# One PSUM pool for score and maxima tiles, one exponential for two heads, and a third buffer of rows, in a fused attention and feed-forward kernel

**Profiler page.** The page is one execution under the profiler, slowest core; times in us unless marked ns, Lnnn a source line. Parts: engine busy times, 40 slices in busy tenths (PEclk is TensorE's granted clock), DMA queues, the critical chain, the costliest instruction groups (busy, mean ns, idle before and its releaser), DMA issues.

```text
span 1083.1 us, 18296 instructions
## 1 busy us (share of the span) xinstructions
PE 807.2 (75%) x7033; PEld 381.3 (35%) x7033; DVE 678.0 (63%) x1185; ACT 498.5 (46%) x992; POOL 195.9 (18%) x255
## 2 busy tenths in 40 slices
PE   4487789777576877777888767788877677877667
PEld 2143445333232432233434322434432233422135
DVE  6484563654688786667576657757567587576133
ACT  3234243334334566645353564544356545366621
POOL 8110500003000411112012041111205012111010
PEclk9689888889788798899897999988898899998788
DMA  2312220011210002000000021000000210000000
GB/s 64 112 31 56 80 79 27 20 31 31 89 29 18 16 16 89 20 27 16 15 16 13 5 75 29 20 12 16 15 17 1 89 30 16 15 16 16 21 1 20
DMA packets 45765, 35.44 MB, mean 33 GB/s; under 512 B 10952, under 2 KB 45424, under 8 KB 45552
## 3 DMA queue, kind: packets, MB, share of 16 engines
q1 hardware_dynamic: 43824, 33.73, 10.5%
q10 hardware_dynamic: 1856, 0.55, 0.3%
HBM read 23.37 MB, written 10.49 MB: 31 GB/s over the span
## 4 chain that ended last, share of the span: by engine, by line
PE 45%; DVE 26%; SPq 9%; ACT 9%; issue 5%; DMA 3%; POOL 2%; DVEq 0%; POOLq 0%; ACTq 0%
PE pv_bank L571 13%; DVE neg_max L1189 10%; SPq L1549 8%; PE score_bank L538 6%; ACT probs L973 5%; PE max_bank L509 4%; PE max_bank L789 4%; DVE neg_max_low_keys L1189 3%; PE max_bank L805 3%; PE max_bank L604 2%; DMA k_rows<-qk_parts 2%; PE max_bank L517 2%; PE max_bank L744 2%; DVE stats L1204 2%; PE score_bank L547 1%
## 5 line engine op out<-in xcount | busy, mean ns | idle before, releaser
L973 ACT ACTIVATE probs<-score_bank 128x512 f32<-128x512 f32 (+2 forms) x784 | 392.8, 551 | 398.2 <-PE score_bank L538 241.2
L1189 DVE TENSOR_REDUCE neg_max<-max_bank 128x4 f32<-128x1024 f32 (+3 forms) x256 | 269.1, 1071 | 179.0 <-PE max_bank L517 178.3
L509 PE MATMUL max_bank<-k_rows,q_rows 62*128 62x256 bf16 (+3 forms) x1024 | 150.2, 334 | 111.8 <-DVE neg_max L1189 46.3
L571 PE MATMUL pv_bank<-probs,v_all 128*9 128x512 f32 (+3 forms) x2112 | 214.1, 528 | 2.2 <-POOL probs L1608 2.2
L538 PE MATMUL score_bank<-q_rows,k_rows 64*128 64x512 bf16 (+3 forms) x1056 | 153.9, 330 | 82.6 <-ACT probs L973 67.2
L1608 POOL TENSOR_SCALAR_AFFINE_SELECT probs<-probs 128x512 f32<-128x512 f32 x128 | 83.7, 656 | 594.3 <-ACT probs L973 593.6
L1189 DVE TENSOR_REDUCE neg_max_low_keys<-max_bank 128x2 f32<-128x1024 f32 x128 | 153.5, 1220 | 47.3 <-PE max_bank L509 46.9
L509 PEld LDWEIGHTS max_bank<-k_rows,q_rows 62*128 62x128 bf16 x1024 | 44.5, 97 | 216.4 <-DVE neg_max L1189 71.8
L538 PEld LDWEIGHTS score_bank<-q_rows,k_rows 64*128 64x128 bf16 x1056 | 49.5, 97 | 177.9 <-ACT probs L973 111.0
L571 PEld LDWEIGHTS pv_bank<-probs,v_all 128*9 128x9 f32 x2112 | 47.6, 96 | 120.2 <-issue 83.9
L517 PE MATMUL max_bank<-causal_n,ident_by_half 64*128 64x128 bf16 (+2 forms) x768 | 55.9, 225 | 0.0
(11 more groups left out here) (215 smaller groups left out, 825.1 us busy)
## 6 DMA issues: line engine op xcount, KB each, us to landing
qk_parts<-qk_split SPq DMA_DIRECT2D x24, 384.0 KB, 3.3
q_rows<-qk_parts SPq DMA_DIRECT2D x96, 48.0 KB
k_rows<-qk_parts SPq DMA_DIRECT2D x96, 48.0 KB
q_rows<-qk_parts SPq DMA_DIRECT2D x96, 32.0 KB
k_rows<-qk_parts SPq DMA_DIRECT2D x96, 32.0 KB
q_rows<-qk_parts SPq DMA_DIRECT2D x96, 16.0 KB
k_rows<-qk_parts SPq DMA_DIRECT2D x96, 16.0 KB
q_rows<-neg_max_rows SPq DMA_DIRECT2D x96, 4.0 KB
```

The costliest lines, as they stand in the source:

```text
L509: mm = nc.tensor.matmul(bank[:, e, u, 0:nk], QA[g.par][rows, qb // HQ, i, qb % HQ * P:(qb % HQ + 1) * P], KA[g.par][rows, i, k0:k0 + nk], ...
L571: mm = nc.tensor.matmul(pv[j * VW:j * VW + HD + 1, at:at + nq], VALL[:, g.heads.start + j, kb, :], PR[:, j, own:own + nq], start=new, stop ...
L973: nc.scalar.activation(PR[:, heads[0]:heads[-1] + 1:2, own:own + nq], bank[:, 0:len(heads) * nq].rearrange("p (h q) -> p h q", h=len(heads ...
L1189: v.tensor_reduce(dst[:, :, pairs[0]:pairs[0] + ni, qb], src[:, :, :, 0:nk], AX.X, ALU.max, negate=True).then_inc(D_RING.empty, 1)
```

**Timings so far.**

- time, median of 3: 1081.91 us (1081.3 to 1085.59)
- profiled execution, its own time: 1084.85 us
- its span in the profile: 1083.1 us
- TensorE busy: 807.2 us (75%)
- VectorE busy: 678.0 us (63%)
- ScalarE busy: 498.5 us (46%)
- GpSimd busy: 195.9 us (18%)
- mean granted TensorE clock: 0.881

**Task.**

```python
def reference(x, ...):
    x = x + local_and_latent_attention(_layernorm(x))   # window 128, 16 heads of 8
    x = x + _L0_ffn_ref(_layernorm(x), ...)
    x = x + _L0_attn_b_ref(_layernorm(x), ...)          # attention over channels
    x = x + _L0_ffn_ref(_layernorm(x), ...)
    return x

def _L0_ffn_ref(x, n1_w, qkv_w, o_w, n2_w, gate_w, up_w, down_w):
    x = x + attn(rmsnorm(x, n1_w), qkv_w, o_w)          # below
    x = x + moe(rmsnorm(x, n2_w), gate_w, up_w, down_w)
    return x

def attn(x, qkv_w, o_w):
    b, s, d = x.shape
    hd = d // H
    qkv = (x @ qkv_w.T).reshape(b, s, 3, H, hd).transpose(2, 0, 3, 1, 4)
    q, k, v = (qkv[0], qkv[1], qkv[2])
    a = jnp.einsum('bhqd,bhkd->bhqk', q, k) * hd ** (-0.5)
    mask = jnp.triu(jnp.ones((s, s), dtype=bool), 1)
    a = jax.nn.softmax(jnp.where(mask, -1000000000.0, a), axis=-1)
    out = jnp.einsum('bhqk,bhkd->bhqd', a, v).transpose(0, 2, 1, 3).reshape(b, s, d)
    return out @ o_w.T
```

**Change tried.**

- Scores and maxima share one pool: three wide PSUM tensors of 1024 columns (two banks each) and one of 512. A wide tile takes the pair that was used longest ago, and TensorE waits for whatever read it last, VectorE or ScalarE. A narrow tile of the side work takes the single bank, or half of a pair when that one was used within the last three fills.
- The two heads of a score tile (upper and lower half of the array) lie in one pair, and one exponential covers both: 128 x 1024 elements in place of two of 128 x 512. There is one signal for the pair. In the local stage one such tile holds four heads.
- Rows of queries and keys have three buffers instead of two, and groups that don't open a batch are loaded two groups ahead.
- Probabilities have eight slots of 256 queries instead of six; in the causal stages the product with the values comes three tiles behind its scores instead of two.
- The queries and keys of a chunk are stored by one DMA in place of two; the full-precision copies of keys lie in idle tensors in place of one of their own; the spare rows of the added buffer are cleared by GpSimd at the start, in another order.

Left out of the diff: the calls of `fill` in the side work, which get `wide=True` where a tile needs more than 512 columns (the feed-forward's also `hold=1`), a wait that it adds between two Tanh, and the naming of the copies.

```diff
@@ -34,10 +34,12 @@
 PAIRS = BH // 2
 NEG = -1.0e30
 HSCALE = float(1.0 / np.sqrt(HD))
-MAX_RING, ST_RING = 2, 3
-SLOTS, SLOT = 6, 256
+WIDE_BANKS = 3
+ROWS_BEHIND = 2
+SLOTS, SLOT = 8, 256
 HQ = TPB // 2
-STORES = 2 * 16
+STORES = 16
+BUFFERS = 3
 LOADS = 2 * 2 * PARTS * 16
@@ -68,7 +70,7 @@
                 self.steps.append((m[0], m[1], m[2], m[3], n == 0, n == len(mine) - 1, m[4]))
         self.tiles = []
         for s in self.steps:
-            self.tiles.append([((0,), (1,)), ((2,), (3,))] if s[3] > 256 else [((0, 2), (1, 3))])
+            self.tiles.append([(0,), (1,)] if s[3] > 256 else [(0, 1)])
         self.maxes = []
         for qb in range(TPB):
             end = (qb + 1) * P
...
@@ -124,6 +126,48 @@
         self.due.append((self.filled, name))
 
 
+class Banks:
+
+
+
+
+    def __init__(self, wide, single):
+        self.wide, self.single = wide, single
+        self.user = {}
+        self.stamp = {}
+        self.now = 0
+        self.looping = False
+
+    def last(self, units):
+        return max(self.stamp.get(u, -9) for u in units)
+
+    def place(self, pe, ring, n, wide, hold):
+        pairs = [(2 * k, 2 * k + 1) for k in range(len(self.wide))]
+        alone = 2 * len(self.wide)
+        if wide:
+            units = min(pairs, key=self.last)
+            bank = self.wide[units[0] // 2][:, :]
+        else:
+            units = (alone,)
+            if self.looping and self.last(units) > self.now - 3:
+                units = min(pairs, key=self.last)[:1]
+            elif not self.looping:
+                units = min([(u,) for p in pairs for u in p] + [(alone,)], key=self.last)
+            u = units[0]
+            bank = self.single[:, :] if u == alone else self.wide[u // 2][:, u % 2 * 512:(u % 2 + 1) * 512]
+        need = {}
+        for u in units:
+            if u in self.user:
+                other, m = self.user[u]
+                need[other] = max(need.get(other, 0), m)
+            self.user[u] = (ring, n)
+            self.stamp[u] = self.now + hold
+        self.now += 1
+        for other, m in need.items():
+            pe.wait_ge(other.empty, m)
+        return bank
+
+
 class Ring(Turns):
@@ -133,25 +177,24 @@
         self.banks, self.full, self.empty = banks, full, empty
         self.taken = 0
         self.at = {}
-
-    def fill(self, pe, name, turn="side"):
-        n = self.filled
+        self.where = []
+
+    def fill(self, pe, name, turn="side", wide=False, hold=0):
         self.filled += 1
-        self.at.setdefault(name, []).append(n + 1)
+        self.at.setdefault(name, []).append(self.filled)
         self.names.append(name)
         self.turns.append(turn)
-        if n >= len(self.banks):
-            pe.wait_ge(self.empty, n - len(self.banks) + 1)
-        return self.banks[n % len(self.banks)]
+        self.where.append(self.banks.place(pe, self, self.filled, wide, hold))
+        return self.where[-1]
 
     def take(self, eng, name):
         assert self.names[self.taken] == name, (self.names[self.taken], name)
         self.taken += 1
         eng.wait_ge(self.full, self.taken)
-        return self.banks[(self.taken - 1) % len(self.banks)]
+        return self.where[self.taken - 1]
 
     def bank(self, name, n):
-        return self.banks[(self.at[name][n] - 1) % len(self.banks)]
+        return self.where[self.at[name][n] - 1]
 
     def wait_drained(self, eng, name, n=-1):
         eng.wait_ge(self.empty, self.at[name][n])
...
@@ -228,7 +271,7 @@
         for e in p.ring:
             at = g.n + begin + (end - begin) * done / p.max_columns
             if g.n == 0:
-                at = -1.0 if e == "a" or e < p.second + MAX_RING else LATE_AT * done / p.max_columns
+                at = -1.0 if e == "a" or e < p.second + ROWS_BEHIND else LATE_AT * done / p.max_columns
             events.append((at, len(events), g, e))
             if e != "a":
                 done += p.maxes[e][3] * len(p.maxes[e][1]) * 2
@@ -262,7 +305,7 @@
 
 def program(nc, ins, out):
     x_in = ins["L0_attn_a_x"]
-    scratch = nc.dram_tensor("qk_parts", [2, B, PARTS, HD, H, S], BF16, kind="Internal")
+    scratch = nc.dram_tensor("qk_parts", [B, 2, PARTS, HD, H, S], BF16, kind="Internal")
     with ExitStack() as ctx:
         def sb(name, shape, dt=F32):
             return ctx.enter_context(nc.sbuf_tensor(name, shape, dt))
@@ -273,8 +316,7 @@
         def sem(name):
             return ctx.enter_context(nc.semaphore(name))
 
-        mx = [pb(f"max_bank{i}", [P, 1024]) for i in range(MAX_RING)]
-        st = [pb(f"score_bank{i}", [P, 512]) for i in range(ST_RING)]
+        BANKS = Banks([pb(f"wide_bank{i}", [P, 1024]) for i in range(WIDE_BANKS)], pb("single_bank", [P, 512]))
         pv = pb("pv_bank", [P, 512])
 
         X = sb("x", [P, TILES, D])
@@ -283,9 +325,8 @@
         HT = sb("normed_t", [P, B * S])
         O = sb("attn_out", [P, TILES, D])
         QKP = [sb(f"qk_split{b}", [P, 2, PARTS, S], BF16) for b in range(B)]
-        k_full = sb("k_full", [P, S])
-        QA = [sb(f"q_rows{i}", [P, CPB, G // 2, CH], BF16) for i in range(2)]
-        KA = [sb(f"k_rows{i}", [P, G // 2, S], BF16) for i in range(2)]
+        QA = [sb(f"q_rows{i}", [P, CPB, G // 2, CH], BF16) for i in range(BUFFERS)]
+        KA = [sb(f"k_rows{i}", [P, G // 2, S], BF16) for i in range(BUFFERS)]
         VALL = sb("v_all", [P, B * H, TPB, HD + 1])
         PR = sb("probs", [P, G, SLOTS * SLOT])
         UT = sb("pv_t", [P, B * HG * S])
...
@@ -500,9 +542,9 @@
         def pe_max_tile(pe, g, n):
             qb, pairs, k0, nk, m = g.plan.maxes[n]
             if n in (0, g.plan.second):
-                pe.wait_ge(s_load[g.par][n > 0], (g.n // 2 + 1) * LOADS)
+                pe.wait_ge(s_load[g.par][n > 0], (g.n // BUFFERS + 1) * LOADS)
             mask = loc_n if g.plan.local else caus_n
-            bank = D_RING.fill(pe, "max", "core")[:, :].rearrange("p (e i k) -> p e i k", e=2, i=len(pairs))
+            bank = D_RING.fill(pe, "max", "core", wide=True).rearrange("p (e i k) -> p e i k", e=2, i=len(pairs))
             for u, i in enumerate(pairs):
                 for e in range(2):
                     rows = half_rows(e, TOP)
@@ -524,31 +566,27 @@
             rows = D_RING.fill(pe, f"rows{half}", "core")[:, :].bitcast(BF16)
             nc.tensor.transpose(rows[:, 0:P], nmax2[:, half, :], idb[:, :]).then_inc(D_RING.full, 1)
 
-        def pe_score_pair(pe, g, k, m):
+        def pe_score_tile(pe, g, k, m):
             c, kb, q0, nq, _, _, mask = g.plan.steps[k]
             if k in (0, g.plan.chunk) and m == 0:
                 pe.wait_ge(s_rows[k > 0], (g.n + 1) * 32)
-            tiles = g.plan.tiles[k][m]
+            pairs = g.plan.tiles[k][m]
             masks = mask is not None and g.plan.local
-            banks = [A_RING.fill(pe, f"score{g.n}.{k}", "core") for _ in tiles]
-            n = len(tiles[0])
-            for u in range(n):
+            bank = A_RING.fill(pe, f"score{g.n}.{k}", "core", wide=True).rearrange("p (e c) -> p e c", e=2)
+            for u, i in enumerate(pairs):
                 for e in range(2):
-                    at, i, rows = u * nq, tiles[e][u] // 2, half_rows(e)
-                    mm = nc.tensor.matmul(banks[e][:, at:at + nq], KA[g.par][rows, i, kb * P:(kb + 1) * P],
+                    rows = half_rows(e)
+                    mm = nc.tensor.matmul(bank[:, e, u * nq:(u + 1) * nq], KA[g.par][rows, i, kb * P:(kb + 1) * P],
                                           QA[g.par][rows, c, i, q0 - c * CH:q0 - c * CH + nq], start=u == 0,
                                           stop=not masks, skip_group_check=True)
-                    if not masks and u == n - 1:
-                        mm.then_inc(A_RING.full, 1)
             for r in range(2 if masks else 0):
                 for e in range(2):
                     rows = half_rows(e)
-                    part = banks[e][:, 0:n * nq].rearrange("p (h q) -> p h q", h=n)
+                    part = bank[:, e, 0:len(pairs) * nq].rearrange("p (i q) -> p i q", i=len(pairs))
                     mm = nc.tensor.matmul(part[:, :, 0:mask[1]], eyeh[rows, r, :],
-                                          loc_t[rows, r, None, mask[0]:mask[0] + mask[1]].broadcast_to([R, n, mask[1]]),
+                                          loc_t[rows, r, None, mask[0]:mask[0] + mask[1]].broadcast_to([R, len(pairs), mask[1]]),
                                           start=False, stop=r == 1, skip_group_check=True)
-                    if r == 1:
-                        mm.then_inc(A_RING.full, 1)
+            mm.then_inc(A_RING.full, 1)
             if mask is not None and not g.plan.local and m == len(g.plan.tiles[k]) - 1:
                 POOL_TURNS.turn(f"mask{g.n}.{k}")
...
@@ -923,6 +961,7 @@
             in_order(pe_latent_queries(pe, 1))
             pe.wait_ge(s_pv0, 1)
             into = 0
+            BANKS.looping = True
             for i, m in order:
                 g, k = steps[i]
```

(117 more changed lines are left out.)

5 lines of the change are left out of this document (2 added, 3 removed).

**Predicted.** No single engine was taken as the bound: TensorE is busy 807.2 of 1083.1 us, the rest handed between banks and loads. Terms -25 - 25 - 3 + 13 = -40 us gave 1042 us, range 1010 to 1080.

**Effect.** Change in run time: -5.9%.

The changed kernel takes 1027.23 us, the median of four executions from 1015.16 to 1036.2 us, against 1081.61 us for the kernel before (1071.47 to 1085.59). The ratio is 0.9413, with a 95% interval of 0.9301 to 0.9526. By that ratio the change saves 63 us, by the medians 54 us; the two profiled spans differ by 69.8 us (1083.1 and 1013.3).

A forecast was written before the change was run, and what follows sets the result against it.

The forecast's parts named there:

- the sum: Whole kernel: -25 - 25 - 3 + 13 = -40 us, for a predicted 1042 us.
- Third buffer: TensorE's waits for rows of keys and queries: rows loaded a group earlier save 20 of 35.5 us, and 5 us beside.
- The 5 us of VectorE and ScalarE beside it: Waiting by VectorE and ScalarE, saved by earlier loads beside TensorE's 20 us: 5 us more.
- Exponentials and banks: TensorE's waits: three wide pairs take about 25 of 67.2 us for exponentials; delayed reductions add 13 to 62.3 us for maxima.
- Joined exponential: ScalarE: one exponential replaces two of 599 ns, about 174 ns less for each of 272 pairs, 47 us; ScalarE only 46% busy.
- Slots and lag: Probabilities and mask: eight slots and the longer lag before a mask save little, some 3 us.
- The way to slower: Shared pairs: VectorE's side work and late large exponentials double waits on maxima (+62 us) against 50 saved, about 1094 us; slower 0.12.

**Why the prediction was right in direction and range, and which of its steps were not.**

The prediction of 1042 us (1010 to 1080) was right in direction and range: it gave 40 us of gain, and the change measured 1027.23 us, by the ratio of 0.9413 some 63 us and by the medians 54 us, so the sum was a quarter to a third too small. The main cause is the third buffer of rows. With it alone the kernel before took 1052.91 us, ratio 0.9722, 30 us less; with two buffers put back in the changed kernel it took 1059.55 us, ratio 0.9788, some 40 us more. The second is the PSUM pool, the three wide pairs that scores and maxima share; alone, with two buffers, two exponentials for each tile, six slots and a lag of two, it gave 20 us (1060.4 us, ratio 0.9816). The rest, 13 us by the difference (63 - 30 - 20) and uncertain by as much, was not traced to one part. With two buffers, the joined exponential, the eight slots and the longer lag added only 3 us to the pool (ratio 0.9788 against 0.9816), which is within the noise; the remaining 10 us appear only with the third buffer in. Of the 24 groups of heads, 0 to 7 are local and 8 to 23 causal. In the local groups buffer and pool add: 24 us with the buffer alone, 12 us with all but the buffer, 39 us with both.

Third buffer, forecast at 25 us: 20 of the 35.5 us of TensorE's waits for rows, and 5 us beside them. The mechanism was right, and it acts where the forecast put it: in the local stage the issue of the loads made 14.4% of the chain of waits, and it makes 6.3% after the change, 4.0% with the buffer alone, and 16.2% in the changed kernel with two buffers. The wait itself shrank by 16 us with the buffer alone. In the changed kernel it is 27.1 us, which is 8 us less than before, but 24.5 us less than with two buffers (51.6 us): the pool alone lengthens the wait for rows (to 49.0 us), and the buffer takes that back. The 5 us of VectorE and ScalarE beside it were not separated by any trace. What was missed is TensorE's busy time: with the buffer alone its 7033 products took 793.7 us in place of 807.2 us, at a mean clock of 0.892 in place of 0.881. In the changed kernel's local groups 1 to 7 it was idle 16 us less and busy 18 us less (clock 0.86 to 0.94), while the clock of the causal groups 8 to 22, with nearly the same idle time (162.9 and 155.3 us), stayed at 0.90. So shorter pauses and a higher clock went together, stage by stage; no run changed one of them by itself.

Exponentials and banks, forecast at -25 us for the waits of TensorE for exponentials and +13 us for reductions that now hold scores too. Both directions were right, both terms were undersized, and the errors cancelled by luck: the waits for exponentials went from 67.2 to 11.3 us, and those for reductions from 62.3 us (maxima tiles alone) to 106.2 us, of which 60.6 us are score tiles. That is 12 us less in all, as the two terms had it, by larger steps both ways. In the causal groups before the last the pool alone changed nothing (690.9 against 690.2 us). Its 20 us came from places that the sum didn't have: about 11 us from the local groups (one trace each, where two traces of the same local work differed by 4.6 us), and 13 us from the last group, which has no maxima beside it and can use all three pairs for scores. There the time went from 31.5 to 18.1 us and the granted clock from 0.73 to 1.00.

Joined exponential, forecast as 47 us less of ScalarE's time that hardly count. The mean durations were right (two of 599 ns became one of 1031 ns), but the 47 us were not: instructions that follow each other overlap. 544 times 599 ns are 326 us, while the group was busy only 298.5 us, and after it is 277.6 us; so 21 us went for that form and 30 us for the engine (498.5 to 468.1 us). The Trainium skill, page "ScalarE: Activation LUTs", section "What ACT_TABLE_LOAD costs", gives 186 ns + 0.833 ns per element for an ACTIVATE with immediate scale and bias, and an overlap of about 93 ns for back-to-back ones. The estimate by that page is 612 and 1039 ns for 512 and 1024 elements, and the traces agree with 606 and 1031 ns; their overlap is near it, some 0.12 us, as two exponentials of 599 ns in a row took 1.08 us. That ScalarE's own time hardly counts was not refuted. Splitting the exponentials again in the changed kernel took 18 us more by the ratios (0.9577 against 0.9413) and 8 us by the medians, but the intervals overlap a little, TensorE's idle time stayed the same (239 us), and the difference is all in the granted clock, which varies as much between executions of one kernel.

Slots and lag, forecast at -3 us. Its size is not refuted for the change as a whole: the changed kernel with six slots and a lag of two took 1026.47 us, ratio 0.9499, 9 us more by the ratios with overlapping intervals. What failed is that the lag was taken for a small term that stands by itself. With the old rings (two banks for maxima, three for scores), two exponentials and the third buffer, the lag of three cost 29 us: 1083.97 us against 1054.79 us, with all else the same. The longer lag was harmless only together with the pool and the joined exponential; which of these two makes it bearable was not separated.

The way to slower (waits on reductions doubling) was a real one. Those waits did rise, by 44 us, but the waits for exponentials fell by 56 us.

TensorE's clock had no term in the forecast, and this is a large thing to leave out: of the 69.8 us between the spans, 33.3 us are shorter busy time of TensorE at the same count of products, 18 us of them in the local groups 1 to 7 and 8 us in the last group (128 products fell into its stretch after, 139 before). How much of this is the change and how much the spread between executions is known only to some 10 us. The Trainium skill, page "TensorE: Matmul & The Clock Gate", section "What's actually happening", says that the throttled clock is the default and activity releases it; the last group, where shorter pauses came with a clock of 1.00 in place of 0.73, agrees.

**To carry to other kernels.**

A wait of TensorE may cost more than its length where the granted clock around it is below 1: look whether the same products are slower in that stretch than elsewhere, and add what they would give back. Banks shared by two consumers gave nothing here while both were busy (690.9 against 690.2 us), but they pay where one of the consumers has nothing to do, so look at the first and the last stretch by themselves. A constant of the schedule, such as a lag, should be judged together with the banks that it was set for: with the old banks the longer lag cost here 29 us. A part of a change is best both added alone and taken out of the whole: the third buffer gave 30 us one way and some 40 us the other, beside a wait for rows that the pool had raised from 35.5 to some 50 us.

**What was not expected of the hardware.**

The same 16 products of probabilities and values took 3.17 us and 1.69 us in the last group of the two kernels, a factor of 1.9, near that between the two levels of the clock. Executions of one and the same kernel spread, mostly with their mean granted clock: the changed kernel with two exponentials took 1028.4 us at 0.895 and 1041.41 us at 0.881, and the kernel before 1071.91 us at 0.896 and 1085.64 us at 0.878. With such a spread, differences under some 10 to 15 us between two variants stay unclear with four executions each.
